# A gated feed-forward stage: order of the input tiles, release of the gate banks, and place of each pair's second batch

### Which function is being tuned?

```python
def _act_fake_quant(x, clip_factor):
    scale = jax.nn.sigmoid(clip_factor) * jnp.max(jnp.abs(x)) / QMAX
    return jnp.clip(_ste_round(x / scale), -QMAX - 1.0, QMAX) * scale
...
xq = _act_fake_quant(x, clip_x[0])                               # x: layernorm(h), 16 x 333 x 256
gate = jnp.einsum('bsh,ih->bsi', xq, _weight_fake_quant(w_gate)) # 704 x 256
up = jnp.einsum('bsh,ih->bsi', xq, _weight_fake_quant(w_up))     # 704 x 256
h = _act_fake_quant(jax.nn.silu(gate) * up, clip_down[0])
return jnp.einsum('bsi,hi->bsh', h, _weight_fake_quant(w_down))
```

### What was edited?

The overs of the next pair's two batches are split: one tile ahead of each of the first six silus. The transpose of the next pair's first batch moves from ahead of unit 6 to ahead of unit 8, its copy from ahead of unit 7 to ahead of unit 9. The second batch's transpose and copy move into its own pair, ahead of units 2 and 3, and TensorE waits for that copy at unit 5, the sixth. One semaphore for gate and up together becomes two; a gate bank is free with the silu of its earlier unit instead of the product, an up bank with the product as before. At the start only the first batch is transposed and copied ahead of the loop.

```diff
--- before.py
+++ after.py
@@ -36,7 +36,7 @@
 NS = 5
 NM = (NU + 1) // 2
 
-OVER_AT, TURN_AT, COPY_AT = (0, 2), (6, 9), (7, 10)
+TURN_AT, COPY_AT = (8, 2), (9, 3)
 SLOTS = (0, 1)
 
 
@@ -379,7 +379,8 @@
         zi_ready = sem("zi_ready")
         zt_done = sem("zt_done")
         xq_ready = sem("xq_ready")
-        gu_done = sem("gu_done")
+        gate_done = sem("gate_done")
+        up_done = sem("up_done")
         silu_ready = sem("silu_ready")
         hidn_ready = sem("hidn_ready")
         hmax_ready = sem("hmax_ready")
@@ -853,21 +854,25 @@
                 last.then_inc(zt_done, 1)
 
             def gated(i, par, more):
-                pe.wait_ge(xq_ready, i * 2 + 4)
+                pe.wait_ge(xq_ready, i * 2 + 3)
                 for u in range(NU):
-                    if more and u in TURN_AT:
-                        turn_zi(i + 1, 1 - par, TURN_AT.index(u))
+                    if more and u == TURN_AT[0]:
+                        turn_zi(i + 1, 1 - par, 0)
+                    if u == TURN_AT[1]:
+                        turn_zi(i, par, 1)
+                    if u == FC:
+                        pe.wait_ge(xq_ready, i * 2 + 4)
                     n = i * NU + u
-                    pe.wait_ge(hidn_ready, n + (u < 2))
                     gb, ub = PS[2 * (u % 3)], PS[2 * (u % 3) + 1]
-                    for w_, bank in ((wgT, gb), (wuT, ub)):
+                    for w_, bank, free in ((wgT, gb, silu_ready), (wuT, ub, hidn_ready)):
+                        pe.wait_ge(free, n + (u < 2))
                         for b in ((0, 1) if u == NU - 1 else (u // FC,)):
                             a = FC if u == NU - 1 else u % FC
                             rows = slice(FH * b, FH * b + FH) if u == NU - 1 else slice(0, P)
                             for k in range(KC):
                                 last = mm(bank[rows, 0:T], w_[:, k, a * P:min(FF, (a + 1) * P)],
                                           xq[par][b][:, k, 0:T], start=(k == 0), stop=(k == KC - 1))
-                    last.then_inc(gu_done, 1)
+                        last.then_inc((gate_done, up_done)[bank is ub], 1)
 
             def across(n):
                 pe.wait_ge(zmax_ready, n)
@@ -875,8 +880,7 @@
 
             across(1)
             busy(24)()
-            for b in SLOTS:
-                turn_zi(0, 0, b)
+            turn_zi(0, 0, 0)
             pair_loop(pe, gated)
             across(2)
 
@@ -903,7 +907,7 @@
 
             nc.scalar.preload_act_table_set("natural_log_exp_and_others")
             act.wait_ge(first_ready, 16 * N_FIRST)
-            nc.scalar.mul(bq[:, 1:2], bq[:, 0:1], -1.0)
+            nc.scalar.mul(bq[:, 1:2], bq[:, 0:1], -1.0).then_inc(silu_ready, 2)
 
             def ew_exp():
                 act.wait_ge(const_ready, 16 * N_CONST)
@@ -1057,14 +1061,14 @@
 
 
             nc.scalar.preload_act_table_set("silu_and_others")
-            def over_step(i, b):
+            def over_step(i, b, t):
                 j = i * 2 + b
                 act.wait_ge(zab_ready, 1)
                 act.wait_ge(zr_ready, j + 1)
-                for t in range(TILES):
-                    last = a_(zy[b][:, t, :], h2[:, j, t, :], ACT.Identity, bias=zb[:, bass.ds(j * TILES + t, 1)],
-                              scale=za[:, bass.ds(j * TILES + t, 1)])
-                last.then_inc(zy_ready, 1)
+                last = a_(zy[b][:, t, :], h2[:, j, t, :], ACT.Identity, bias=zb[:, bass.ds(j * TILES + t, 1)],
+                          scale=za[:, bass.ds(j * TILES + t, 1)])
+                if t == TILES - 1:
+                    last.then_inc(zy_ready, 1)
 
             def copy_xq(i, par, b):
                 act.wait_ge(zt_done, i * 2 + b + 3)
@@ -1073,20 +1077,22 @@
 
             def gated(i, par, more):
                 for u in range(NU):
-                    if more and u in OVER_AT:
-                        over_step(i + 1, OVER_AT.index(u))
-                    if more and u in COPY_AT:
-                        copy_xq(i + 1, 1 - par, COPY_AT.index(u))
+                    if more and u < 2 * TILES:
+                        over_step(i + 1, u // TILES, u % TILES)
+                    if more and u == COPY_AT[0]:
+                        copy_xq(i + 1, 1 - par, 0)
+                    if u == COPY_AT[1]:
+                        copy_xq(i, par, 1)
                     n = i * NU + u
-                    act.wait_ge(gu_done, n + 1)
+                    act.wait_ge(gate_done, n + 1)
                     act.wait_ge(hidn_ready, n + (u < 2))
                     a = FC if u == NU - 1 else u % FC
                     a_(sg[u % 3], PS[2 * (u % 3)][:, 0:T], ACT.Silu, scale=c12[:, 0, a:a + 1]).then_inc(silu_ready, 1)
 
             for b in SLOTS:
-                over_step(0, b)
-            for b in SLOTS:
-                copy_xq(0, 0, b)
+                for t in range(TILES):
+                    over_step(0, b, t)
+            copy_xq(0, 0, 0)
             pair_loop(act, gated)
 
 
@@ -1415,7 +1421,8 @@
             def gated(i, par, more):
                 for u in range(NU):
                     a = FC if u == NU - 1 else u % FC
-                    dve.wait_ge(silu_ready, i * NU + u + 1)
+                    dve.wait_ge(silu_ready, i * NU + u + 3)
+                    dve.wait_ge(up_done, i * NU + u + 1)
                     stt(hidden[:, i, u, :], PS[2 * (u % 3) + 1][:, 0:T], c12[:, 1, a:a + 1], sg[u % 3],
                         ALU.mult, ALU.mult).then_inc(hidn_ready, 1)
                     if u and u % 2 == 0:
```

### What did one profiled run look like?

How to read it: one execution, slowest core, us unless ns; L and a number is a source line. 1 busy time by engine, 2 the same in 40 slices (tenths; PEclk the granted TensorE clock), 3 DMA queues, 4 the chain that set the end, 5 groups by cost and what they waited for, 6 DMA issues and landing times.

```text
span 946.4 us, 15338 instructions
## 1 busy us (share of the span) xinstructions
PE 870.6 (92%) x5195; PEld 619.2 (65%) x5195; DVE 653.4 (69%) x1669; ACT 470.9 (50%) x880; POOL 253.2 (27%) x223
## 2 busy tenths in 40 slices
PE   5899999999999999999999999999989997767886
PEld 4667777777777777777767676767666664333453
DVE  3565767676767576767676757676667866888697
ACT  2445353535454545444444454544435337777782
POOL 2222221212121222122221212122131013665054
PEclk9989999999999999999999999999987999999999
DMA  8200110101000001010100010000110000000033
GB/s 218 59 1 1 27 27 2 26 2 26 0 25 0 25 0 25 0 25 0 25 0 25 1 25 7 19 3 0 48 53 1 1 1 1 1 0 1 1 115 116
DMA packets 18852, 22.05 MB, mean 23 GB/s; under 512 B 3733, under 2 KB 15238, under 8 KB 18822
## 3 DMA queue, kind: packets, MB, share of 16 engines
q1 hardware_dynamic: 18822, 21.66, 8.2%
HBM read 16.20 MB, written 5.46 MB: 23 GB/s over the span
## 4 chain that ended last, share of the span: by engine, by line
PE 78%; POOL 6%; DVE 5%; issue 4%; ACT 4%; SPq 1%; DMA 1%; DVEq 0%; ACTq 0%; POOLq 0%
PE bank L802 13%; PE bank L791 12%; PE bank L683 10%; PE bank L710 9%; PE bank L638 6%; POOL wts L1536 4%; PE bank L624 3%; PE bank L662 3%; PE bank L778 3%; PE bank L749 3%; PE bank L763 3%; PE bank L829 2%; PE bank L632 2%; PE bank L669 1%; PE bank L699 1%
## 5 line engine op out<-in xcount | busy, mean ns | idle before, releaser
L1498 POOL TENSOR_TENSOR arena<-arena,poolc 128x3 f32<-128x3 f32 (+1 forms) x48 | 49.5, 1032 | 439.4 <-DVE arena L1202 439.4
L802 PE MATMUL bank<-wts,arena 128*128 128x256 f32 (+1 forms) x576 | 127.7, 379 | 0.0
L683 PE MATMUL bank<-arena,wts 128*128 128x333 f32 x384 | 120.0, 445 | 0.0
L802 PEld LDWEIGHTS bank<-wts,arena 128*128 128x128 f32 (+1 forms) x576 | 101.0, 176 | 24.0
L791 PE MATMUL bank<-arena,wts 128*128 128x333 f32 x384 | 112.6, 447 | 1.1 <-ACT arena L1031 0.2
L791 PEld LDWEIGHTS bank<-arena,wts 128*128 128x128 f32 x384 | 71.4, 189 | 39.6 <-ACT arena L1031 7.7
L710 PE MATMUL bank<-wts,arena 128*128 128x256 f32 x384 | 91.3, 387 | 0.0
L683 PEld LDWEIGHTS bank<-arena,wts 128*128 128x128 f32 x384 | 70.7, 190 | 26.2 <-DVE arena L1275 0.2
L710 PEld LDWEIGHTS bank<-wts,arena 128*128 128x128 f32 x384 | 72.6, 193 | 17.9 <-issue 7.9
L1351 DVE TENSOR_TENSOR h<-bank,arena 128x256 f32 (+3 forms) x48 | 17.3, 416 | 78.9 <-PE bank L802 78.9
L1038 ACT ACTIVATE arena<-bank,b1c 128x333 f32<-128x333 f32 x96 | 49.6, 534 | 35.4 <-PE bank L791 35.3
(11 more groups left out here) (187 smaller groups left out, 1704.0 us busy)
## 6 DMA issues: line engine op xcount, KB each, us to landing
arena<-in_x SPq DMA_DIRECT2D x32, 256.0 KB, 3.5
out<-wts SPq DMA_DIRECT2D x16, 256.0 KB
wts<-in_W SPq DMA_DIRECT2D x2, 768.0 KB, 5.6
arena<-in_txt SPq DMA_DIRECT2D x16, 77.0 KB
out<-wts SPq DMA_DIRECT2D x16, 77.0 KB
arena<-in_w_down SPq DMA_DIRECT2D x1, 704.0 KB, 5.3
arena<-in_w_gate SPq DMA_DIRECT2D x1, 640.0 KB, 4.1
arena<-in_w_up SPq DMA_DIRECT2D x1, 640.0 KB, 6.3
```

The lines of the kernel that those rows point to most:

```text
L683: last = mm(bk[b][:, 0:T], W[:, k, m * P:(m + 1) * P], w.xn[:, k, 0:T], start=(k == 0), stop=(k == KC - 1))
L802: last = mm(bk[2 - t][0:n, 0:D], w.hid[:, k, t0:t0 + n], W2[:, k, :], start=(k == 0), stop=(k == MC - 1), skip_group_check=True)
L1498: g.tensor_tensor(w.rs[:, 0, 0:n], w.pw[:, 0, 0:n], poolc[:, 0:n], ALU.pow).then_inc(sem_r, 1)
```

### How long did it take before?

| what | value |
|---|---|
| median of 3 runs | 952.38 us (949.47 to 952.59) |
| profiled execution, its own time | 948.16 us |
| span of that execution | 946.4 us |
| busy: TensorE (PE) / VectorE (DVE) / ScalarE (ACT) / GpSimd (POOL) | 870.6 / 653.4 / 470.9 / 253.2 us |
| gate stage, first matmul to last maximum | 788.9 to 882.3 us |

### What was expected?

A ring of waits through GpSimd was taken to bound the gate stage at 11.75 us a pair. Seven periods at 9.9 save 13.0 us, the start 0.5: 952.4 - 13.5, say 939 us, in 934.5 to 945 (8 in 10).

### Did it help?

The kernel now needs 1.1% less time.

The changed kernel takes 940.63 us (median of 4 runs, 937.85 to 941.57), the kernel before 950.92 us in the same comparison: a ratio of 0.9887, 95% interval 0.9856 to 0.9917, or about 10.3 us less. The profiled execution took 940.95 us, with a span of 938.9 us.

A forecast was written before the change was run, and what follows sets the result against it.

The forecast's parts named there:

- the ring through GpSimd: Gate stage: overs, GpSimd's roundings (7.47 us), second batch's transpose and two more units set the 11.75 us a pair.
- what is left is VectorE: Gate stage, after GpSimd's wait is opened: VectorE's products and maxima bound the pair, 9.44 us, with ScalarE's 9.30 close behind.
- VectorE's unbroken 9.44 us: Last pair of the gate stage, nothing prepared for a next: VectorE's products and maxima run back to back, 872.85 to 882.29.
- 9.9 us a pair: Gate stage: estimated new period, as three buffers won't hide every VectorE-ScalarE mismatch; seven periods save 13.0 us.
- The start: Ahead of the first matmul: one transpose and copy fewer, saving perhaps 0.5 us.
- The stages behind are untouched: After the gate stage: no change in time was expected.
- The way to the other side: Gate stage: later overs make TensorE wait for GpSimd at the ninth unit, some 12.2 us a pair, 955.5 us; slower 0.03.

### Why was the prediction right, and where its terms were off?

**The cause.** The change made the kernel faster by 1.1% (ratio 0.9887, interval 0.9856 to 0.9917; 950.92 to 940.63 us), because the gate stage's period fell from 11.75 to 10.24 us a pair: seven periods give 10.6 us, and the stage as a whole shrank by 10.43 us. Two limits were lifted together: the ring through GpSimd, and behind it the gate banks held until the product, with silus that stood behind three overs at a time. Neither part sufficed alone:

| kernel | period of a pair, us |
|---|---|
| before | 11.75 |
| gate banks free with the silu, alone | 11.46 |
| second batch in its own pair, alone | 11.03 |
| both, overs still three at a time | 10.41 |
| second batch and single overs, gate banks held | 10.69 |
| the whole change | 10.24 |

One difference is hidden in the table: in its last three rows the first batch's transpose and copy stand ahead of units 8 and 9, in the first three ahead of 6 and 7. No run moved these alone.

**The ring: right, but not the only limit.** The prediction said that a ring closed by the second batch's transpose (overs, two roundings of GpSimd, transpose, two more units) set the 11.75 us, with no engine full. The trace before has that ring, with TensorE's transpose waiting for GpSimd's clip (L1538) and the next overs behind it (the two units that it put at about 4 us are 3.6, from the clip's end at 821.42 to the last of the overs at 825.02):

```profile
821.46 0.51 PE L851 MATMUL bank<-identb,wts 128*128 128x128 bf16 x6 [0.43 <-POOL wts L1538]
...
824.04 1.58 ACT L1065 ACTIVATE wts<-h,zb,za 128x256 f32 x3
```

With that batch moved alone, no transpose waited for GpSimd any more; with GpSimd's clips cut to 8 columns in the old order, the period fell too, to 11.15 us. So the ring was there. The Trainium skill, in "Perfetto Trace Analysis", section "Identifying the Most-Contended Engine", has the engine with the highest occupancy as the one to work on first. In the gate stage before, that was VectorE (9.72 of 11.75 us), and what gave way was work on GpSimd (7.21 of 11.75) and an order: here the occupancy didn't name the limit.

**The step that failed: "what is left is VectorE".** With the ring open, the prediction went straight to VectorE's unbroken 9.44 us and mentioned the gate banks and the single overs without a price. But with the second batch's transpose and copy moved alone the period stopped at 11.03 us, and the kernel took 947.12 us against 949.77 (ratio 0.9967). Behind the ring lay a second limit: a silu stood behind three overs that took 1.58 us together, VectorE waited 1.28 us for it, and TensorE could refill the gate bank only after the product. The same wait of 1.28 us was in the trace before, inside the ring's period, with TensorE's wait for the product behind it:

```profile
828.51 0.56 DVE L1419 SCALAR_TENSOR_TENSOR arena<-bank,c,wts 128x333 f32 x1 [1.28 <-ACT wts L1084]
...
829.13 0.46 PE L868 MATMUL bank<-wts,wgT 128*128 128x333 bf16 x2 [1.01 <-DVE arena L1419]
```

With gate banks held until the product again and the rest of the change kept, the period rose from 10.24 to 10.69 us, so their release is worth 0.45 us; with the overs three at a time again it rose to 10.41, so splitting them is worth 0.17. Of the 0.79 us from 11.03 to 10.24 the remaining 0.17 was not taken apart: the two may need each other, or the later place of the first batch's transpose and copy may help. On the splitting the Trainium skill, in "Perfetto Trace Analysis", section "Optimizing Scalar/DVE Operations", says that where ScalarE isn't saturated but leaves bubbles on others, "breaking up instructions may allow work to be completed sooner". The run agrees, with those 0.17 us a pair. The total came out near because the change held both remedies, and in part by luck: the forecast took 13.5 us off and 10.3 came, but it started from 952.38 us, and the kernel before took 950.92 in the comparison.

**The mis-sized term: 9.9 us a pair.** The prediction allowed 0.46 us above VectorE's 9.44 for mismatches; it was 0.80, which over seven periods is 2.4 us of the 13.0 it had summed. The first six units of a pair hold six overs and one copy besides the silus, ScalarE runs without a break from the second of these overs on, and VectorE waits for two silus, 0.22 and 0.35 us, and loses some overlap between its products (busy 9.63 us a pair instead of 9.44). With the overs cut to 8 columns the period was 9.63 us, so at least 0.61 of the 0.80 us is ScalarE's, as the short overs still took 0.38 us each. The rest was not taken apart; in that run one transpose of each middle pair also waited for GpSimd's clip, its weight load 0.3 us.

**The start: right.** One transpose and one copy fewer ahead of the first matmul were put at 0.5 us; the trace has 0.65.

**"The stages behind are untouched": not quite.** The 44 idle matmuls between the gate stage and the next took 10.93 us in the changed kernel's trace instead of 9.66, at a granted clock of 0.81 and 0.85 in the two stretches of 5 us around their start. The next stage's input was ready 3.10 us before the last of them let it start (1.88 us in the kernel before), so what they lose goes into the time. With the waits ahead of them this put the first matmul of the next stage 11.34 us behind the last maximum, not 9.95: 1.39 us given back. "TensorE: Matmul & The Clock Gate" of the Trainium skill, section "What's actually happening", has only two states of that clock, 1.2 and 2.4 GHz, and the trace agrees: the matmuls issue 0.43 us apart at first, while 44 of them in 9.66 us make 0.22 us at full clock. Why the clock held in the one trace of the kernel before and fell in this one wasn't tested, nor whether fewer idle matmuls would have done. The sum of the trace is then -0.65 - 10.43 + 1.39 = -9.7 us from the first over on; the medians differ by 10.3.

**The way to the other side did not come.** It had TensorE standing at the ninth unit until GpSimd was done. In a middle pair of the changed kernel's trace GpSimd's clip ends at 827.35 us, and the transpose's first matmul runs at 827.51 with no wait recorded; in the first and the last of the seven pairs its weight load waits 0.17 and 0.19 us for that clip. The room was there, but hardly any was left.

### What carries over to other kernels?

Where a period is longer than any engine's busy time, look for a ring of waits; behind that ring there may be another limit that the chain of waits doesn't show, as here. So read the waits of every engine within the period, and price each as the next limit, before going down to the busiest engine's floor. A buffer should be released by the instruction that reads it last, not by the last instruction of its unit: here a gate bank released by the silu and not by the product was worth 0.45 us a pair with the rest of the change in place, though only 0.29 while the ring was closed, and then nothing that could be measured in the time (ratio 0.9998). Two changes that each move little can still be right together, so a part should be judged with the limit in front of it lifted.

### What was not expected of the hardware?

The idle matmuls that are there to keep the clock up didn't do so in a reliable way. In the seven other traces of this study they took 10.93 to 12.33 us, and not the 9.66 of the kernel before; in two of the seven they began at full pace, and the clock fell behind the third and the sixth of them. With the gate banks freed alone, the gate stage was 2.03 us shorter and the stretch behind it 2.77 us longer (12.72 against 9.95 us), which fits a time that didn't change (ratio 0.9998). In the changed kernel's trace their weight loads run like this:

```profile
...
874.37 0.15 PEld L830 LDWEIGHTS bank<-identb 128*128 128x128 bf16 x1 [0.28 <-issue]
874.79 0.15 PEld L830 LDWEIGHTS bank<-identb 128*128 128x128 bf16 x1 [0.28 <-issue]
...
876.50 7.88 PEld L830 LDWEIGHTS bank<-identb 128*128 128x128 bf16 x37 [0.28 <-issue]
```

The first ones stand 0.43 us apart, the 37 behind them 7.88 / 37 = 0.21 us: twice the rate.
